# Choosing half of the rows: counted ranks replaced by a digit-by-digit threshold search and prefix sums

**Profile.** One profiled execution on the slowest core, in us unless ns is written; L12 is line 12 of the kernel. 1 busy time (PEld: TensorE's weight loads), 2 busy tenths in 40 slices (PEclk: granted clock), 3 DMA queues, 4 the chain that ended last, 5 costly groups with the idle time before them and its releaser, 6 DMA issues. The chain is left out here.

```text
span 3648.2 us, 65203 instructions
## 1 busy us (share of the span) xinstructions
PE 2839.4 (78%) x19355; PEld 2049.5 (56%) x19355; DVE 2488.9 (68%) x4377; ACT 1249.6 (34%) x2848; POOL 1349.2 (37%) x1341
## 2 busy tenths in 40 slices
PE   0695999999999999959839993499999997971093
PEld 0353555555555565537626672279888897761052
DVE  5543788878787878757526655689999996753712
ACT  0241555555555555530101110245544453210010
POOL 2585666666666666602131504320000001212203
PEclk9996999999999999979659997689999998975596
DMA  3226998989889898821132221000000001001012
GB/s 127 60 82 192 263 264 254 259 253 258 253 252 260 255 257 257 255 64 30 53 93 88 85 69 41 15 9 11 10 10 11 10 11 30 22 23 21 19 48 59
DMA packets 249627, 422.89 MB, mean 116 GB/s; under 512 B 57962, under 2 KB 161786, under 8 KB 249347
## 3 DMA queue, kind: packets, MB, share of 16 engines
q0 software_dynamic: 89584, 230.84, 23.1%
q1 hardware_dynamic: 156544, 184.93, 17.1%
q10 hardware_dynamic: 3344, 5.11, 0.4%
HBM read 507.09 MB, written 150.66 MB: 180 GB/s over the span
## 5 line engine op out<-in xcount | busy, mean ns | idle before, releaser
L1078 POOL DMA_INDIRECT edge_kv<-scratch_kv,edge_idx x784 | 811.8, 1035 | 460.1 <-DVE edge_vals L1176 246.1
L1422 PE MATMUL edge_ps_o<-edge_vals,edge_onehot 128*128 128x264 f32 x1568 | 440.2, 404 | 9.3 <-issue 1.4
L2684 PE MATMUL msg_ps_o<-all_fp,msg_at 125*123 125x256 bf16 x3375 | 430.9, 276 | 15.3 <-ACT msg_at L2715 12.0
L1103 DVE TENSOR_TENSOR edge_prod<-edge_ps_q,edge_kv 128x512 f32<-128x512 f32 x392 | 260.7, 683 | 243.8 <-PE edge_ps_q L1338 228.4
L1288 ACT ACTIVATE edge_rows<-edge_ps_o 128x264 f32<-128x264 f32 x784 | 293.2, 392 | 311.3 <-PE edge_ps_o L1422 298.7
L2684 PEld LDWEIGHTS msg_ps_o<-all_fp,msg_at 125*123 125x123 bf16 x3375 | 368.9, 136 | 20.7 <-ACT msg_at L2715 14.4
L1422 PEld LDWEIGHTS edge_ps_o<-edge_vals,edge_onehot 128*128 128x128 f32 x1568 | 259.6, 190 | 172.0 <-ACT edge_rows L1288 120.0
L1216 ACT ACTIVATE edge_hid<-edge_ps_h,edge_b 128x512 f32<-128x512 f32 x392 | 248.2, 684 | 221.3 <-PE edge_ps_h L1307 221.3
L1338 PE MATMUL edge_ps_q<-edge_qw,edge_slots 128*128 128x256 bf16 x2352 | 304.4, 282 | 5.7 <-DMA edge_qw<-scratch_qc 5.5
L1338 PEld LDWEIGHTS edge_ps_q<-edge_qw,edge_slots 128*128 128x128 bf16 x2352 | 221.7, 101 | 129.2 <-issue 92.8
L2774 DVE TENSOR_TENSOR msg_lom<-all_colb,msg_lo_t 128x1500 bf16<-128x1500 bf16 (+1 forms) x180 | 268.6, 1492 | 22.7 <-DVE msg_x L2818 3.7
(11 more groups left out here) (503 smaller groups left out, 5084.6 us busy)
## 6 DMA issues: line engine op xcount, KB each, us to landing
edge_qw<-scratch_qc SPq DMA_DIRECT2D x980, 192.0 KB
scratch_part<-edge_rows SPq DMA_DIRECT2D x196, 396.0 KB
scratch_part<-edge_rows SPq DMA_DIRECT2D x196, 132.0 KB
edge_sgb<-scratch_seg SPq DMA_DIRECT2D x98, 256.0 KB, 5.0
edge_ef<-in_edge_t_dram SPq DMA_DIRECT2D x98, 256.0 KB, 4.4
ffn_w<-in_L_ffn_w_dram SPq DMA_DIRECT2D x18, 1024.0 KB, 7.7
edge_kv<-scratch_kv,edge_idx POOLq DMA_INDIRECT x784
scratch_kv<-tab_kvrow SPq DMA_DIRECT2D x25, 250.0 KB
```

The lines of the kernel that those rows point to most:

```text
L1078: pool.indirect_dma_start(kv[p][:, t, :], None, K.kv_d, bass.IndirectOffsetOnAxis(ap=idx[p][:, t:t + 1], axis=0)).then_inc(rows_in[p][q], 16)
L1103: dve.tensor_tensor(prod[:, 2 * h:2 * h + 2, :], ps_q[h][:].rearrange("e (t d) -> e t d", t=2), kv[pp][:, s * QT + 2 * h:s * QT + 2 * h + ...
L1422: pe.matmul(ps_o[t % 2][:, 0:RW], onehot[q % 2][:, t, :], vals[q % 2][:, t, :], start=True, stop=True).then_inc(out_done, 1)
L2684: m = pe.matmul(ps_o[gl % 3][0:GR, 0:D], at[gl % 3][:, h, :], K.fp[:, h, k, :], start=h == 0 and k == 0, stop=h == NT - 1 and k == 2)
```

**Old kernel.**

| | us |
|---|---|
| median of 3 runs | 3649.12 |
| lowest and highest | 3646.23 and 3652.99 |
| the profiled execution's own time | 3649.97 |
| its span, first to last instruction | 3648.2 |
| stage topk, from SP's first issue to the next stage's first | 3238.57 to 3462.23 |

**Computes.**

```python
# xn = layernorm(x), 3125 rows of 256, one batch
weights = (jnp.einsum('bsd,do->bso', xn, wr) + br)[..., 0]   # one weight per row
k = max(1, int(0.5 * s)); kk = k - 1                          # s = 3125, kk = 1561
_, idx = jax.lax.top_k(weights, k)
sel_idx = idx[:, :kk]                                         # the 1561 rows of largest weight
sel = jnp.take_along_axis(xn, sel_idx[:, :, None], axis=1)
h = jax.nn.gelu(jnp.einsum('bkd,dh->bkh', sel, w1) + b1)
y = jnp.einsum('bkh,hd->bkd', h, w2) + b2
y = y * w_sel[..., None]                                      # times the row's own weight
out = x + (zeros.at[batch_idx, sel_idx].set(y) + xn)
```

**Change tried.** Only `route_topk` changes. `K.w_d`, the DRAM copy of the weights, goes. The parts:

- Normalised tiles are written straight into `xall`. The weight of a row is a product with the router's vector, broadcast to all partitions, and a sum along the row, both in one DVE instruction. TensorE, ScalarE's copies and GpSimd's copies go from the loop, and the loop is written out, with the normalisation one tile ahead.
- The bits of each weight are split into two halves of 16 and mapped so that the order of the numbers is that of the weights (`half`, `under`, `flip`, `key`).
- The threshold, the 1561st largest weight, is found one hexadecimal digit at a time, four digits in the upper half and four in the lower: 15 candidate thresholds are compared with the 25 weights of each partition (375 results), TensorE adds them over the partitions with a matrix of ones, DVE sums over tiles, counts how many candidates still have 1561 weights at or above them, and moves the base.
- Weights above the threshold (`sel` 0) and equal to it (`sel` 1) get their places from prefix sums: TensorE with a triangular matrix along the partitions and with ones for the tiles' totals, DVE with a scan along the tiles. Places are thus in the order of the rows, the equal ones behind the larger.
- GpSimd begins its 25 scatters when all places are there. Its add to `K.x` waits for the last normalised tile.

The diff, cut (declarations of tiles and semaphores, and what is removed line by line above):

```diff
         @block.sync
         def _(sp):
-            load_cols(sp, wr[:], I["L1_ffn_wr"].rearrange("n o -> (n o)"), w_in)
-            sp.dma_start(br[:], I["L1_ffn_br"].rearrange("(o n) -> o n", o=1)).then_inc(w_in, 16)
+            sp.dma_start(wr[:], bcast_row(I["L1_ffn_wr"].rearrange("n o -> (n o)"), RT)).then_inc(w_in, 16)
+            sp.dma_start(br[:], bcast_row(I["L1_ffn_br"], RT)).then_inc(w_in, 16)
...
-            sp.wait_ge(w_ready, NT)
-            for i in range(NT):
-                sp.dma_start(K.w_d[i * RT:(i + 1) * RT].rearrange("(p o) -> p o", o=1), K.weight[:, i:i + 1]).then_inc(w_out, 16)
-            sp.wait_ge(w_out, 16 * NT)
-            sp.dma_start(wall[:], bcast_row(K.w_d, RT)).then_inc(wall_in, 16)
...
         def _(pool):
             pool.memset(zero[:], 0.0).then_inc(consts, 1)
+            pool.memset(onesb[:], 1.0).then_inc(consts, 1)
+            pool.memset(carry[:], 1.0).then_inc(consts, 1)
             pool.wait_ge(consts, 3)
+            pool.memset(carry[:, :, 0:1], 0.0).then_inc(consts, 1)
+            pool.wait_ge(xn_ready, NT)
             pool.tensor_tensor(K.x[:], K.x[:], xall[:], ALU.add).then_inc(summed, 1)
             pool.wait_ge(zeroed, 32)
+            pool.wait_ge(placing, 1)
+            pool.nop(nofuse=True)
             for i in range(NT):
-                if i % UN == 0:
-                    pool.wait_ge(step, 5 * (i // UN) + 4)
                 pool.indirect_dma_start(K.tbuf_d, bass.IndirectOffsetOnAxis(ap=place[:, i:i + 1], axis=0), xall[:, i, :], None,
                                         bounds_check=TOPK - 1, oob_is_err=False).then_inc(placed, 16)
...
         def _(dve):
...
+            dve.wait_ge(measured, 2 * NT + 2)
+            dve.wait_ge(w_in, 32)
+
+            def normalise(i):
+                dve.tensor_scalar(xall[:, i, :], K.x[:, i, :], mv[:, i, 0:1], rdev[:, i:i + 1],
+                                  ALU.subtract, ALU.mult).then_inc(xn_ready, 1)
+
+            def weigh(i):
+                dve.wait_ge(xn_ready, i + 1)
+                if i >= 2:
+                    dve.wait_ge(dotted, i - 1)
+                dve.scalar_tensor_tensor(out=prod[i % 2][:], in0=xall[:, i, :], scalar=1.0, in1=wr[:],
+                                         op0=ALU.mult, op1=ALU.mult, accum_out=dots[:, i:i + 1]).then_inc(dotted, 1)
+
+            normalise(0)
+            for i in range(NT):
+                if i + 1 < NT:
+                    normalise(i + 1)
+                weigh(i)
+            dve.wait_ge(dotted, NT)
...
+            also(dve.memset(base[0][:], -32768.0))
+            also(dve.memset(base[1][:], 0.0))
+            then(dve.tensor_scalar(K.weight[:], dots[:], br[:, 0:1], None, ALU.add))
+            then(dve.tensor_copy(half[:].rearrange("p i w -> p (i w)"), K.weight[:].bitcast(U16)))
+            also(dve.tensor_scalar(under[:], half[:, :, 1], 32768.0, None, ALU.is_ge))
+            also(dve.tensor_scalar(flip[:, :, 0], half[:, :, 0], -2.0, 65535.0, ALU.mult, ALU.add))
+            then(dve.tensor_scalar(flip[:, :, 1], half[:, :, 1], -2.0, 32767.0, ALU.mult, ALU.add))
+            then(dve.tensor_tensor(flip[:], flip[:], under[:].unsqueeze(2).to_broadcast([RT, NT, 2]), ALU.mult))
+            then(dve.tensor_tensor(key[:], half[:], flip[:], ALU.add))
+            rounds = 0
+            for w, value in enumerate((key[:, :, 1], low[:])):
+                for size in DIGITS:
+                    then(dve.tensor_scalar(thr[:], K.col[0:RT, 1:LV + 1], float(size), base[w][:, 0:1], ALU.mult, ALU.add))
+                    dve.tensor_tensor(over[:], value.unsqueeze(1).to_broadcast([RT, LV, NT]),
+                                      thr[:].unsqueeze(2).to_broadcast([RT, LV, NT]), ALU.is_ge).then_inc(tallied, 1)
+                    rounds += 1
+                    dve.wait_ge(counted, rounds)
+                    then(dve.tensor_reduce(cnt[:], psC[0:RT, 0:LV * NT].rearrange("p (l i) -> p l i", l=LV), AX_X, ALU.add))
+                    then(dve.tensor_scalar(enough[:], cnt[:], float(TOPK), 0.0, ALU.is_ge, ALU.add,
+                                           accum_out=digit[:]))
+                    then(dve.tensor_scalar(base[w][:], digit[:], float(size), base[w][:, 0:1], ALU.mult, ALU.add))
+                if w == 0:
+                    then(dve.tensor_scalar(far[:], key[:, :, 1], base[0][:, 0:1], 65536.0, ALU.subtract, ALU.mult))
+                    then(dve.tensor_tensor(low[:], far[:], key[:, :, 0], ALU.add))
+            dve.tensor_scalar(sel[:, 0, :], low[:], base[1][:, 0:1], None, ALU.is_gt).then_inc(picked, 1)
+            dve.tensor_scalar(sel[:, 1, :], low[:], base[1][:, 0:1], None, ALU.is_equal).then_inc(picked, 1)
+            flat = "p w i -> p (w i)"
             dve.wait_ge(consts, 4)
+            dve.wait_ge(ranked, 1)
+            then(dve.tensor_copy(tot[:].rearrange(flat), psB[0:RT, 0:2 * NT]))
+            then(dve.tensor_tensor_scan(run[:].rearrange(flat), carry[:].rearrange(flat), tot[:].rearrange(flat), 0.0,
+                                        ALU.mult, ALU.add))
+            also(dve.tensor_scalar(more[:], run[:, 0, NT - 1:NT], -float(N), None, ALU.add))
+            then(dve.tensor_tensor(pref[:], run[:], tot[:], ALU.subtract))
+            dve.wait_ge(ranked, 2)
+            then(dve.tensor_tensor(pref[:].rearrange(flat), pref[:].rearrange(flat), psA[0:RT, 0:2 * NT], ALU.add))
+            also(dve.scalar_tensor_tensor(out=part[:, 0, :], in0=pref[:, 0, :], scalar=-float(N), in1=sel[:, 0, :],
+                                          op0=ALU.add, op1=ALU.mult))
+            then(dve.scalar_tensor_tensor(out=part[:, 1, :], in0=pref[:, 1, :], scalar=more[:, 0:1], in1=sel[:, 1, :],
+                                          op0=ALU.add, op1=ALU.mult))
+            then(dve.scalar_tensor_tensor(out=late[:], in0=part[:, 0, :], scalar=float(N), in1=part[:, 1, :],
+                                          op0=ALU.add, op1=ALU.add))
+            dve.tensor_copy(place[:], late[:]).then_inc(placing, 1)
+            dve.tensor_copy(K.slot[:], late[:])
...
         def _(pe):
+            pe.wait_ge(consts, 3)
+            for r in range(2 * len(DIGITS)):
+                pe.wait_ge(tallied, r + 1)
+                pe.matmul(psC[0:RT, 0:LV * NT], onesb[:], over[:].rearrange("p l i -> p (l i)"), start=True, stop=True).then_inc(counted, 1)
+            pe.wait_ge(picked, 2)
+            flat = sel[:].rearrange("p w i -> p (w i)")
+            pe.matmul(psB[0:RT, 0:2 * NT], K.ones[0:RT, 0:RT], flat, start=True, stop=True).then_inc(ranked, 1)
+            pe.matmul(psA[0:RT, 0:2 * NT], K.tri[0:RT, 0:RT], flat, start=True, stop=True).then_inc(ranked, 1)
```

More of the change, by code:

```diff
@@ L18 @@
 I32 = mybir.dt.int32
+U16 = mybir.dt.uint16
 ALU = mybir.AluOpType
@@ L3034, in route_topk @@
     with ctx:
-        wr = sb("wr", [P, KC])
-        br = sb("br", [1, 1])
+        LV = 15
+        wr = sb("wr", [RT, D])
+        br = sb("br", [RT, 1])
         zero = sb("zero", [TKR, 2 * UT, D])
         xall = sb("xall", [RT, NT, D])
[L3039 to L3043, removed]
+        eps = sb("eps", [RT, 1])
+        stats = sb("stats", [RT, NT, 6])
@@ new lines, in route_topk @@
+        mv = sb("mv", [RT, NT, 2])
+        dev = sb("dev", [RT, NT])
+        rdev = sb("rdev", [RT, NT])
+        prod = [sb(f"prod{b}", [RT, D]) for b in range(2)]
+        dots = sb("dots", [RT, NT])
+        half = sb("half", [RT, NT, 2])
+        under = sb("under", [RT, NT])
+        flip = sb("flip", [RT, NT, 2])
+        key = sb("key", [RT, NT, 2])
+        far = sb("far", [RT, NT])
+        low = sb("low", [RT, NT])
+        base = [sb(f"base{w}", [RT, 1]) for w in range(2)]
+        thr = sb("thr", [RT, LV])
@@ L3044, in route_topk @@
+        over = sb("over", [RT, LV, NT], BF16)
+        cnt = sb("cnt", [RT, LV])
+        enough = sb("enough", [RT, LV])
+        digit = sb("digit", [RT, 1])
+        onesb = sb("onesb", [RT, RT], BF16)
+        SEL = [RT, 2, NT]
+        sel = sb("sel", SEL)
+        carry = sb("carry", SEL)
+        tot = sb("tot", SEL)
+        run = sb("run", SEL)
+        pref = sb("pref", SEL)
+        more = sb("more", [RT, 1])
+        part = sb("part", SEL)
         late = sb("late", [RT, NT])
         place = sb("place", [RT, NT], I32)
-        psW = [ps(f"psW{b}") for b in range(2)]
@@ L3056, in route_topk @@
+        tallied = sem("tallied")
         counted = sem("counted")
-        step = sem("step")
+        picked = sem("picked")
+        ranked = sem("ranked")
+        placing = sem("placing")
         zeroed = sem("zeroed")
@@ L3104, in _ @@
         def _(dve):
[L3105 to L3117, removed]
@@ new lines, in _ @@
+            dve.memset(eps[:], EPS).then_inc(measured, 1)
+            for i in range(NT):
+                dve.bn_stats(stats[:, i, :], K.x[:, i, :]).then_inc(measured, 1)
+            dve.wait_ge(measured, NT + 1)
+            for i in range(NT):
```

(23 more changed lines are left out.)

73 lines of the change are left out of this document (9 added, 64 removed).

**Outcome.** The kernel now needs 3.2% less time.

The changed kernel took 3530.78 us (median of four runs, 3524.08 to 3547.62), beside 3651.05 for the kernel before (3646.23 to 3660.24): a ratio of 0.9675, 95% interval 0.9632 to 0.9717. In a later set, five runs of the changed kernel had a median of 3548.39 us (3539.30 to 3559.82) and nine of the kernel before one of 3658.27: 0.9703, 0.9675 to 0.9732. One of those nine took 7445.14 us, a slow run that the ratio leaves out.

A forecast was written before the change was run, and what follows sets the result against it. One engine after another paced the row choice: TensorE, DMA, DVE, GpSimd. The stage's new timeline, term after term, ended at 3353.7 instead of 3462.2 us, 108.5 less; from 3649.97 that gave 3541.5, forecast 3541, range 3526 to 3556.

The forecast's parts named there:

- no hold: Rival: GpSimd's add to K.x runs beside DVE's products without delaying them; 3527 us, chance 0.10.
- slow products: Rival: in the tile loop, the accumulator makes each product cost 0.27 us more, 25 of them 6.7; 3548 us, chance 0.12.
- the load's wait at 0: Before the loop: DVE's wait for the broadcast router weights, taken as 0, with 4 us kept for the range.
- bits: After the tile loop: nine short DVE instructions, mostly one behind the other, 1.6 us.
- places: After the search: two compares, two f32 TensorE passes and a short DVE chain, up to 3310.7 us.
- The hold: At the loop's end: GpSimd's add to K.x delays DVE's 25th product by 13.66 us; bounds 0 and 13.7, upper taken.
- The loop: DVE's 25 normalisations at 0.38 us and products at 0.40: 0.78 a tile, 19.1 us up to the last product but one.
- The search: Threshold search: eight rounds of 2.8 us, bounds 2.4 and 3.4, and 0.5 between the halves; 22.9 us.
- The likeliest one's own range: Range of the main forecast alone, from the search's bounds and the load's 4 us: 3534 to 3549 us.
- Slow turns: Rival: each way to TensorE and back costs 1.2 us more, nine times, 11 us; 3552 us, chance 0.08.
- The scatters: Stage's end: all 25 exposed, 24 at a cadence of 1.495 us plus 6.2 to the next stage, 42.1 us.
- The slower case: Rival: the 25 scatters in one run back up; at 7 us each the kernel takes 3673 us, chance 0.02.

The follow-up runs named there:

- e1: Changed kernel with GpSimd's add to K.x left out; 3530.28 us, stage topk 96.63 us.
- e2: Changed kernel with GpSimd's add waiting for the last product instead of the last normalisation; 3545.73 us, stage topk 110.07 us.
- e5: Changed kernel with the weights formed as before (TensorE loop, GpSimd's row copies), new search kept; 3574.35 us, stage topk 138.70 us.
- e8: Changed kernel with the add to K.x moved from GpSimd to ScalarE, tile by tile; median 3529.51 us, ratio to the kernel before 0.9657, stage topk 96.61 us.
- e4: Changed kernel with only five of the 25 scatters, the other twenty left out; 3508.89 us, stage topk 78.06 us.
- e9: As e8, with DVE's 25 normalisations also moved to ScalarE; median 3527.29 us, ratio to the kernel before 0.9647, stage topk 92.90 us.
- e10: The changed kernel run again, unedited; median 3548.39 us, ratio to the kernel before 0.9703, stage topk 110.03 us.

**Why the prediction was right.**

The forecast was 3541 us; the medians were 3530.78 and 3548.39. The totals alone would not have told the rivals apart: 3530.78 lies nearer to the 3527 of no hold than to 3541, and 3548.39 is the 3548 of slow products. The stage decides. It was forecast at 115.1 us and took 110.06, the saving 108.5 and 113.6. That the profiled execution, 3547.62, came within 6 us of 3541.5 is partly luck: a stage 5.1 shorter than forecast and a start 10.7 later work against each other. By the steps of the stage:

| step | predicted, us | measured, us |
|---|---|---|
| start to loop, the load's wait at 0 | 11.24 | 10.87 |
| loop to the 25th product | 19.1 | 16.38 |
| hold and the step behind it | 14.2 | 13.92 |
| bits | 1.6 | 1.36 |
| search, eight rounds | 22.9 | 20.82 |
| places | 3.1 | 3.07 |
| cast to first scatter | 0.89 | 1.01 |
| scatters to the next stage | 42.1 | 42.63 |

- **The hold** was the only term with bounds far apart, 0 and 13.7. It measured 13.86 (one product), is gone without the add (e1), moves with it (e2, e5) and vanishes when ScalarE does the work (e8). The rows that decided were right to be put ahead of the add's own row of before. The reading of them was too narrow: two tiles of input are not needed (e2: a tensor_scalar of one tile, 13.72; e5: a cast, 9.65). This changed no sum, since some instruction of a kind that is held stood next in line in every version that has GpSimd's large add.
- **The loop** was mis-sized by 2.7 us. A tile is 0.67 and not 0.78: normalisation and product start 0.33 and 0.34 us apart, though each lasts 0.41. I had divided a group's length by its count for the one, and taken the step between products with other operands for the other.
- **Slow products** are refuted: a product of two f32 tiles with an accumulator took 0.41 us, less than the 0.48 of the earlier trace rows. The Trainium skill's sentence that two such sources halve the throughput (Vector Engine (DVE) Microarchitecture Reference, "Points that are easy to get wrong") is not borne out for this form.
- **The search** was 2.1 us too long, 1.4 of it through TensorE's turn: 0.67 us of DVE's idle time where I took 0.85, eight times. The digit count, 0.22 from start to start and not 0.27, gives 0.4 more. The bounds of a round were added up wrongly: by the prediction's own terms they are 2.6 and 3.2 us, not 2.4 and 3.4, and the 2.54 measured lies just below them. The likeliest one's own range then begins near 3537 even with 0.5 a round, not at 3534. The turn over 375 bf16 columns costs hardly more than the one of two f32 passes over 2 columns (0.65); by the row of the matmul, 0.57 of it is TensorE's. Slow turns are refuted with it.
- **The scatters** kept their cadence (1.499 against 1.495), landing after 3.0 to 3.5 us. The slower case did not arise: all 25 exposed cost what the sum said (42.63 against 42.1), and e4 shows that they alone stand at the end.
- **The median.** The stages ahead were taken as unchanged, which their code is; their length varies by more than all the errors above together (stage topk began anywhere from 3232.64 to 3250.62). The stage alone predicts 3651 - 113.6 = 3537, which lies between the two medians.

**What to carry to other kernels.**

Before a large GpSimd instruction on on-chip data is released, ask what DVE will issue next: here an instruction with two on-chip tiles, a tensor_scalar or a cast between on-chip tiles waited for nearly all of it, be it 25 columns wide, while copies out of PSUM, fills and a sum along rows passed. So give the work of that large instruction to ScalarE, as e8 did, or place it under a wait that is there anyway. When a step is made fast, re-read what used to hide under it: the scatters and the add lay under other work before, and are now 42.6 and 13.4 of the 110 us left. Price a chain of small DVE instructions by start-to-start steps in the rows, not by durations, and choose the width of a search round by its fixed part (1.4 of 2.53 us here).

**What was not expected of the hardware.**

- A tensor_scalar of 125x25 that by the profile had started 0.03 us before GpSimd's add was still held for 13.72 us (e2). The kernel before has the same on a small scale: in the stage `message_tables` 19 of the 25 tensor_scalars of L2412 (125x256) start 0.03 or 0.04 us before a copy of GpSimd and last 0.57 to 0.59 us; the other six start at least 0.05 before a GpSimd instruction and last 0.35, and in four of them it is GpSimd's copy that is longer, 0.55 or 0.56 instead of 0.40.
- Copies out of PSUM (0.16) and fills (0.06) passed during the add (e5), and a sum along 512 on-chip columns took its usual 0.69 us beside smaller GpSimd instructions (before).
- ScalarE's activations over 125x256 f32 last 0.585 us each but follow one another every 0.49 (e9).
- Unchanged stages ahead differed by up to 18 us between executions, even on one chip (stage topk began at 3232.64, 3242.87 and 3250.62 in e8, e9 and e10), where the row choice repeated to 0.04 us (110.03, 110.06, and 110.07 with the add moved).
